# A pre-norm attention and ternary FFN layer: splits of two groups and the ternary weights moved, and the later FFN inputs normalized on ScalarE and transposed by the DMA queue

### Which function is being tuned?

```python
x = L0_attn_x                                   # (8, 512, 128) fp32
# attention on layernorm(x), per batch of 512 tokens
qkv = einsum('bsd,fd->bsf', layernorm(x), W) + b
attn = softmax(einsum('bik,bjk->bij', q, k) / 128, axis=1)   # over i
x = x + einsum('bij,bjk->bik', attn, v)
# FFN with ternary weights on layernorm(x), each linear divides its input by its rms
h = gelu(ternary_linear(layernorm(x), w_up))    # 128 -> 512, exact gelu
x = x + ternary_linear(h, w_down)               # 512 -> 128
```

### Which lines change?

Six things, by place:

- Groups 0 and 7 are no longer split. Their `p_head`, `p_rest`, `v_head` and `v_rest` are gone, and a new `weigh_whole` multiplies all four blocks in fp32, 16 products for each group. Group 0's runs in TensorE's body 1, group 7's in two halves, in bodies 8 and 9. The probabilities have two whole buffers, so `exp` waits for `pv_done` two steps back where it waited for `plo_pool`.
- `ternary(0)` moves from VectorE's body 0 to body 7, `ternary(1)` behind the attention loop; `halve_ternary` on GpSimd behind apply_norm(10).
- Small moves at the start: xn of step 1 is shared by VectorE and GpSimd, token_stats(2) comes before it, x_rest(1) after the first maximum, one `compare_below` after apply_norm(2); each token_stats and combine_stats of steps 4 to 6 runs a body later.
- apply_norm(10) moves from VectorE to GpSimd. project_up(9) no longer has transposes(10) ahead of it.
- From step T_DMA = 11 on, xn is made by ScalarE (`apply_norm`, four activations of 128 columns with a scale and a bias for each token, which GpSimd's `norm_columns` makes), rounded to fp16 by ScalarE (`xn_head`, xs_hi), the rest is taken by GpSimd (`xn_rest`, xs_lo), and SyncE issues two DMA transposes which write xT_hi and xT_lo in SBUF. For these five steps TensorE's transposes, ScalarE's x_head and VectorE's x_rest are gone; project_up waits for the DMAs (`xT_moved`).
- xT_hi and xT_lo have three buffers instead of two.

The core of the diff:

```diff
+    T_DMA = A_END + 3
...
-            for g in range(GROUPS):
-                sp.wait_ge(x3_ready, g + 1)
-                sp.dma_start(out_v[g], x[:, g, :]).then_inc(stored, 16)
+            for n in range(T_DMA, B_END + 3):
+                if n < B_END:
...
+                    sp.wait_ge(xs_hi_ready, n - T_DMA + 1)
+                    sp.dma_start_transpose(xT_hi[:, n % 3, :].rearrange("p (t k) -> p t k", t=TILES),
+                                           xs_hi[:, n % 2, :]).then_inc(xT_moved[n % 3], 16)
+                    sp.wait_ge(xs_lo_ready, n - T_DMA + 1)
+                    sp.dma_start_transpose(xT_lo[:, n % 3, :].rearrange("p (t k) -> p t k", t=TILES),
+                                           xs_lo[:, n % 2, :]).then_inc(xT_moved[n % 3], 16)
+                g = n - T_DMA
+                if g < GROUPS:
+                    sp.wait_ge(x3_ready, g + 1)
+                    sp.dma_start(out_v[g], x[:, g, :]).then_inc(stored, 16)
...
+            def apply_norm(n):
+                u = n % 2
+                act.wait_ge(column_ready, n - T_DMA + 1)
...
+                for t in range(TILES):
+                    last = nc.scalar.activation(xn[:, u, t * D:(t + 1) * D], x[:, n % GROUPS, t * D:(t + 1) * D],
+                                                ACT.Identity, bias=shift[:, u, t:t + 1], scale=gain[:, u, t:t + 1])
+                last.then_inc(xn_act, 1)
...
+                nc.scalar.copy(xs_hi[:, n % 2, :], xn[:, n % 2, :]).then_inc(xs_hi_ready, 1)
...
             for s in range(A_END, B_END):
-                if A_END < s < B_END - 1:
-                    x_head(s + 1)
                 gelu(s, 0)
                 gelu(s, 1)
                 gelu(s, 2)
                 h_head(s, 0)
                 h_head(s, 1)
+                if s == A_END + 1:
+                    x_head(s + 1)
                 gelu(s, 3)
                 h_head(s, 2)
                 h_head(s, 3)
+                if A_END < s and s + 2 < B_END:
+                    apply_norm(s + 2)
+                    xn_head(s + 2)
...
             for s in range(A_END + 1, B_END):
                 if s + 2 < B_END:
-                    apply_norm(s + 2)
+                    norm_columns(s + 2)
                 root_meansq(s - 1)
                 if s + 3 < B_END:
                     roots(s + 3)
+                if s + 2 < B_END:
+                    xn_rest(s + 2)
...
-                if s == 0:
-                    token_stats(s + 3)
-                    combine_stats(s + 3)
-                    token_stats(s + 4)
-                    ternary(0)
-                    ternary(1)
...
+            def weigh_whole(s, tiles):
...
+                for t in tiles:
+                    for j in range(TILES):
+                        p = prob[:, s % 2, j, t * P:(t + 1) * P]
+                        last = nc.tensor.matmul(psO[:, t, :], p, v_s[:, s % 2, j, :], start=(j == 0),
+                                                stop=(j == TILES - 1))
...
-            pe.wait_ge(tern_ready, 2)
-            pe.wait_ge(half_ready, 1)
             transposes(A_END + 1)
+            pe.wait_ge(tern_ready, 1)
             project_up(A_END)
+            weigh_whole(A_END - 1, range(0, 2))
             for s in range(A_END + 1, B_END):
-                if s + 1 < B_END:
-                    transposes(s + 1)
                 project_up(s)
                 if s == A_END + 1:
-                    weigh_values(A_END - 1)
+                    transposes(s + 1)
                 sum_squares(s - 1)
...
                 project_down(s - 1)
+                if s == A_END + 1:
+                    weigh_whole(A_END - 1, range(2, TILES))
```

More of the change, by code:

```diff
@@ L190, in build @@
         xlo_ready = sem("xlo_ready")
+        gain_ready = sem("gain_ready")
+        column_ready = sem("column_ready")
+        xn_act = sem("xn_act")
+        xs_hi_ready = sem("xs_hi_ready")
+        xs_lo_ready = sem("xs_lo_ready")
+        xT_moved = [sem(f"xT_moved{i}") for i in range(3)]
         k_done = sem("k_done")
@@ L229, in dve_tiles, with moved, splits @@
             if n == 1:
-                return range(0, TILES)
-            if n == A_END - 1:
-                return range(0, TILES)
-            return range(0, TILES) if n == A_END + 2 else range(0)
+                return range(0, 2)
+            return range(0, TILES) if n == A_END - 1 else range(0)
+        def moved(n):
+            return 32 * sum(1 for m in range(T_DMA, n + 1) if m % 3 == n % 3)
+        def splits(s):
+            return max(0, min(s, A_END - 2))
         def pool_tiles(n):
@@ L354, in _ @@
                     exp(s, j)
-                for j in range(P_SPLIT):
-                    p_head(s, j)
+                if 0 < s < A_END - 1:
+                    for j in range(P_SPLIT):
+                        p_head(s, j)
                 x_head(s + 2)
-                v_head(s)
+                if 0 < s < A_END - 1:
+                    v_head(s)
             for s in range(A_END, B_END):
-                if A_END < s < B_END - 1:
-                    x_head(s + 1)
                 gelu(s, 0)
@@ L433, in _ @@
             roots(1)
+            apply_norm(1)
             pool.wait_ge(thresholds_ready, 1)
             compare_below(0)
-            compare_below(1)
             roots(2)
             apply_norm(2)
+            compare_below(1)
             for s in range(A_END):
                 if s >= 1:
-                    for j in range(P_SPLIT):
-                        p_rest(s - 1, j)
+                    if s >= 2:
+                        for j in range(P_SPLIT):
+                            p_rest(s - 1, j)
                     if s + 2 < A_END:
@@ L448, in _ @@
                         roots(s + 3)
-                if s == 1:
-                    halve_ternary()
-            for j in range(P_SPLIT):
-                p_rest(A_END - 1, j)
+            apply_norm(A_END + 2)
+            halve_ternary()
             roots(A_END + 3)
@@ L664, in _ @@
                 maximum(s, 0)
+                if s == 0:
+                    x_rest(1)
                 maximum(s, 1)
@@ L673, in _ @@
                 exp_bias(s, 1)
-                if s > 0:
+                if s == A_END - 1:
+                    ternary(0)
+                if s > 3:
                     combine_stats(s + 3)
@@ L677, in _ @@
                     apply_norm(s + 2)
+                elif s > 3:
+                    token_stats(s + 4)
                 elif s > 0:
-                    token_stats(s + 4)
+                    token_stats(s + 3)
                 if s + 1 < A_END:
@@ L693, in _ @@
             norm_reciprocal(A_END + 2)
-            apply_norm(A_END + 2)
-            v_rest(A_END - 1)
             combine_stats(A_END + 3)
+            ternary(1)
             h_rest(A_END, 0)
@@ L712, in _ @@
                 h_rest(s, 2)
+                if s == A_END + 1:
+                    x_rest(s + 1)
                 if s + 3 < B_END:
@@ L787, in weigh_values @@
                         nc.tensor.matmul(psO[:, t, :], lo, v_hi[:, u, j, :], start=False, stop=False)
-                    last = nc.tensor.matmul(psO[:, t, :], prob32[:, u, t * P:(t + 1) * P], v_s[:, u, P_SPLIT, :],
+                    last = nc.tensor.matmul(psO[:, t, :], prob[:, u, P_SPLIT, t * P:(t + 1) * P], v_s[:, u, P_SPLIT, :],
                                             start=False, stop=True)
                 last.then_inc(pv_done, 1)
+            def weigh_whole(s, tiles):
+                pe.wait_ge(exp_done, TILES * (s + 1))
+                pe.wait_ge(vs_ready, s + 1)
+                if s >= 1:
+                    pe.wait_ge(x2_ready, s)
+                for t in tiles:
[3 more added lines that the diff above has]
+                                                stop=(j == TILES - 1))
+                if TILES - 1 in tiles:
+                    last.then_inc(pv_done, 1)
             def project_up(s):
                 g = s - A_END
-                pe.wait_ge(xlo_ready, s + 1)
+                if s < T_DMA:
+                    pe.wait_ge(xlo_ready, s + 1)
+                else:
+                    pe.wait_ge(xT_moved[s % 3], moved(s))
                 for c in range(FC):
@@ L863, in _ @@
                 project_values(s)
-                if s >= 1:
+                if s == 1:
+                    weigh_whole(0, range(TILES))
+                elif s > 1:
                     weigh_values(s - 1)
```

107 lines of the change are left out of this document (67 added, 40 removed).

### What does the profiler show before the change?

The page is one execution under the profiler, slowest core; times in us unless marked ns, Lnnn a source line. Parts: engine busy times, 40 slices in busy tenths (PEclk is TensorE's granted clock), DMA queues, the critical chain, the costliest instruction groups (busy, mean ns, idle before and its releaser), DMA issues.

```text
span 139.2 us, 3469 instructions
## 1 busy us (share of the span) xinstructions
PE 120.0 (86%) x1233; PEld 87.6 (63%) x1233; DVE 119.8 (86%) x421; ACT 91.2 (66%) x195; POOL 92.5 (66%) x149
## 2 busy tenths in 40 slices
PE   5895981999999999999979549999898989999770
PEld 1242540767869495956849224997876869788660
DVE  2998999989989898999987898089999999998933
ACT  3273295695959597885939999508494949669100
POOL 2459729889797998798898943417768698430330
PEclk9999999999999999999999965899999999999999
DMA  4990000000000000000000000000202102021022
GB/s 141 302 365 3 2 0 0 5 0 0 7 0 2 0 5 0 0 2 5 0 0 0 0 0 5 0 0 5 78 7 75 44 32 80 0 82 75 0 80 75
DMA packets 2897, 5.14 MB, mean 37 GB/s; under 512 B 448, under 2 KB 576, under 8 KB 2880
## 3 DMA queue, kind: packets, MB, share of 16 engines
q1 hardware_dynamic: 2736, 4.92, 9.9%
q10 hardware_dynamic: 144, 0.00, 0.1%
HBM read 2.82 MB, written 2.10 MB: 35 GB/s over the span
## 4 chain that ended last, share of the span: by engine, by line
DVE 42%; ACT 22%; issue 15%; POOL 9%; PE 7%; DMA 2%; DVEq 0%; POOLq 0%; ACTq 0%
ACT prob L317 11%; DVE psQ L525 9%; ACT p_hi L323 7%; DVE bn L470 5%; DVE xT_lo L501 5%; POOL rms L425 4%; DVE h_lo L567 4%; DVE x L594 3%; DVE xn L495 2%; DVE v_lo L545 2%; DMA x<-in_x 2%; POOL xn L404 2%; DVE mv L483 2%; DVE on_diag L578 2%; DVE tern L513 2%
## 5 line engine op out<-in xcount | busy, mean ns | idle before, releaser
L410 POOL TENSOR_TENSOR p_lo<-prob,p_hi 128x512 f16<-128x512 f32 x24 | 27.9, 1190 | 4.8 <-ACT p_hi L323 4.8
L317 ACT ACTIVATE prob<-psS,nbias,scl 128x512 f32<-128x512 f32 x32 | 24.5, 775 | 5.6 <-DVE nbias L530 5.6
L404 POOL TENSOR_SCALAR xn<-x,nmean,rstd 128x128 f32<-128x128 f32 x50 | 22.1, 455 | 8.4 <-DVE rstd L560 7.4
L567 DVE SCALAR_TENSOR_TENSOR h_lo<-h_hi,psS 128x512 f16<-128x512 f16 x32 | 20.7, 679 | 0.7 <-ACT h_hi L339 0.5
L525 DVE TENSOR_REDUCE psQ<-psS 128x1 f32<-128x512 f32 x32 | 20.6, 688 | 0.0
L785 PE MATMUL psO<-v_hi,p_hi 128*128 128x128 f16 x96 | 18.3, 223 | 1.1 <-DVE v_lo L545 1.0
L425 POOL TENSOR_TENSOR rms<-meansq,p_half 128x4 f32<-128x4 f32 x8 | 8.1, 1006 | 16.3 <-DVE on_diag L578 16.3
L332 ACT ACTIVATE psS<-psS 128x512 f32<-128x512 f32 x32 | 17.8, 599 | 1.4 <-PE psS L802 1.4
L786 PE MATMUL psO<-v_lo,p_hi 128*128 128x128 f16 x96 | 18.1, 222 | 0.0
L787 PE MATMUL psO<-v_hi,p_lo 128*128 128x128 f16 x96 | 18.1, 222 | 0.0
L339 ACT ACTIVATE h_hi<-psS 128x512 f16<-128x512 f32 x32 | 17.7, 623 | 0.0
(11 more groups left out here) (119 smaller groups left out, 342.0 us busy)
## 6 DMA issues: line engine op xcount, KB each, us to landing
x<-in_x SPq DMA_DIRECT2D x8, 256.0 KB, 5.1
out<-x SPq DMA_DIRECT2D x8, 256.0 KB, 2.0
ffn_w<-in_w_up_t SPq DMA_DIRECT2D x1, 256.0 KB, 4.4
ffn_w<-in_w_down_t SPq DMA_DIRECT2D x1, 256.0 KB, 4.6
w_nat<-in_w SPq DMA_DIRECT2D x1, 192.0 KB, 2.9
b_col<-in_b_cols ACTq DMA_DIRECT2D x1, 1.5 KB, 3.1
```

The costliest lines, as they stand in the source:

```text
L317: nc.scalar.activation(out, psS[j][:, :], ACT.Exp, bias=nbias[:, j:j + 1], scale=scl[:, EXP_SCALE:EXP_SCALE + 1], accum_out=psums[:, j:j + ...
L404: last = nc.gpsimd.tensor_scalar(xn[:, u, t * D:(t + 1) * D], x[:, n % GROUPS, t * D:(t + 1) * D], nmean[:, u, t:t + 1], rstd[:, u, t:t + ...
L410: nc.gpsimd.tensor_tensor(p_lo[:, s % 2, j, :], prob[:, j, :], p_hi[:, s % 2, j, :], ALU.subtract).then_inc(plo_pool, 1)
L567: nc.vector.scalar_tensor_tensor(out=h_lo[:, s % 2, c, :], in0=h_hi[:, s % 2, c, :], scalar=-1.0 / S_H, in1=psS[c][:, :], op0=ALU.mult, op ...
```

### What were the times without the change?

| what | us |
|---|---|
| median of 3 runs (141.54 to 141.92) | 141.78 |
| the profiled execution, its own time | 140.96 |
| its span, first to last instruction | 139.2 |
| busy in the span: PE / DVE / ACT / POOL | 120.0 / 119.8 / 91.2 / 92.5 |
| mean granted TensorE clock | 0.975 |

### Did it help?

Run time went down by 5.2%.

The changed kernel took **134.82 us**, the kernel before 141.66 in the same comparison: a ratio of 0.9484, with a 95% interval from 0.9381 to 0.9586, so it is 5.2% faster (one of its four executions took 407.96 us, for a reason that isn't known, and is in the median but not in the ratio; the others took 133.03 to 134.85). The forecast was 135.5 in a range from 132.8 to 143.0. The profiled execution took 134.85, its span 133.1.

The account below looks back on a forecast made before the run. TensorE was taken to bound attention bodies, VectorE FFN bodies, with idling and a halved clock between. Leads of 2.5 (start) and 3.8 (gelu(15)) sum to 6.3: 141.78 - 6.3 = 135.5 us, range 132.8 to 143.0.

Parts of the forecast that it names:

- The transition: Between attention and FFN: TensorE's idle time shrinks from 2.9 to 0.8, full clock kept, gelu(10) 4.0 us earlier.
- The FFN loop: From project_up(s) to project_up(s+2): two bodies last at least 9.6 us + L; gelu(15) 3.8 us earlier in all.
- L: FFN, a DMA transpose's time from issue to landing: taken as 3.0 us; beyond 2.1 each us costs 2 in the whole.
- ScalarE's body: FFN bodies: ScalarE would need 5.85 us, setting the body if the transposed parts were always there in time.
- Rival 1: At project_up(12) and project_up(14): the DMA becomes the bound, L is 7, 143.5 us; chance 0.20 with its neighbourhood.
- The start: Start of the attention: divide_values(0) 3.4 us earlier, transposes(3) 2.6 earlier, 2.5 of it counted as lead.
- gives nothing more: TensorE bounds: Start: removing group 0's p_head casts (1.66 us) and its p_rest on GpSimd was to add no gain.
- Rival 3: Start: the lead is lost, as fp32 products in a row cost more or exponentials come no earlier; 138.0 us, chance 0.08.
- The 0.8 by which the forecast put the median above the profiled execution: Whole kernel: the median of the runs was taken as 0.8 us above the profiled execution.
- Rival 2: Between the halves: the clock falls all the same, costing about 3.5 us, 139.0 us; chance 0.12.

Follow-up runs that it names:

- e7: Changed kernel with the transition undone: group 7 split, xn of step 10 on VectorE, transposes(10) ahead of project_up(9); 138.69 us, ratio 0.9794.
- e4: Changed kernel with one more DMA transpose per step from 11 on, xs_lo into an unused buffer, project_up waiting for it too; 137.51 us, ratio 0.97.
- e10: Changed kernel with group 0 split again, the ternary products left where the change put them; 136.27 us, ratio 0.9641.
- c0: The changed kernel run and profiled a second time, no edit; 133.16 us, ratio 0.9411, span 131.5.
- e6: Changed kernel with both ternary products back at the end of VectorE's body 0; 134.18 us, ratio 0.9484.
- e5: Changed kernel with each group's store issued between the two DMA transposes of the next step; 133.41 us, ratio 0.9458.
- e9: Changed kernel with no store issued before the last DMA transpose; 133.01 us, ratio 0.9441.
- e8: Changed kernel with combine_stats and roots of step s+3 earlier and one of four xn tiles on GpSimd from step 11; 132.64 us, ratio 0.9411.

### Why was the prediction right in its sum, and where it missed?

**The transition** went by the forecast's steps. From transposes(3), gelu(8) was to come after 49.45 and came after 49.38; project_up(9) after 52.2, came after 52.31; project_up(10) after 61.1, came after 60.60. TensorE idled 1.37 ahead of project_up(9), not 0.8, without losing the clock. e7 shows the mechanism from the other side. The forecast's 4.0 was 0.5 short, mostly because the second half of the fp32 product took 1.84 (85.90 to 87.74) and not 2.2, as below.

**The FFN loop** was sized well. The forecast had 9.6 us from project_up(s) to the issue of xT_lo(s+2), and L of 3.0. The rows have 9.54 (87.74 to 97.28) and 9.56 (100.68 to 110.24), with an L of 3.40 and 2.88 up to project_up. With 5.31 from project_up(14) to project_up(15) (5.25 in the forecast) that makes the stage 30.69 where 30.45 was forecast. The path is the forecast's too: GpSimd starts the roots 6.21 behind project_up(10) (93.95), where the forecast had combine_stats done at 6.05. ScalarE's body was mis-sized by 0.25: 6.10 for 5.85, since the four activations took 1.7 (92.24 to the cast at 93.95) where 1.2 was assumed, against 0.2 to 0.3 saved in the rest. That didn't enter the sum, as the DMA loop bounds both pairs of bodies. Rival 1 didn't come: L stayed far under its 7. e4 shows that the loop has no slack to take a longer L: one more issue in each step costs 3.4.

On the price of a transpose the Trainium skill was cited with two pages. "VectorE: DVE Perf Modes", section "The three transpose paths", would give 5.2 us for four blocks in a row, the estimate made from it ahead of the run; at the forecast's 2 us for each us of L that is 139.9, between the forecast and rival 1's 143.5. It doesn't hold here: the trace has a median of 2.4 to 2.6 from issue to landing for all four, 1.2 of it the issue. In landing time the trace agrees with "Advanced Engine Details and Errata", section "X-Bar Transpose (TRN2)", that such transposes are as fast as regular DMAs: the stores landed in 2.3, though with twice the bytes, 256 KB for 128 KB.

**The start** missed in two steps. First, the size of a term: 16 fp32 products were put at 16 x 0.27 + 0.19 = 4.5; they took 3.62 (23.52 to 27.14), 0.226 each with the hand-over to the transposes. The 0.27 was the distance from an fp32 product to the next one of another kind, not that of a stream. Second, a cause: the sentence that removing the p_head of group 0 and its p_rest on GpSimd "gives nothing more: TensorE bounds". TensorE didn't bound there, it waited 2.87, and behind the ternary products stood a second wait: x_head(2) behind ScalarE's casts. With the ternary products gone but the casts still there (e10), project_keys(2) starts 1.2 later than in c0; with the casts gone but the ternary products back (e6), 0.9 later. Of the 3.4 by which divide_values(0) was to move, the forecast gave 0.9 to the earlier exponentials, which came (1.0), and the rest to the ternary products and a token_stats, with nothing for the casts. It still came to 20.8 for project_keys(2), and c0 has 20.94. That agreement is luck: the change took out both waits, so the wrong split between them doesn't show in the time.

The price of the ternary products depended on the group 0 split too: 2.29 beside p_lo, 1.38 without it. The Trainium skill says in "SBUF", section "Who interferes with whom", that a VectorE instruction with two SBUF inputs contends with a GpSimd instruction that reads SBUF. The rows agree: the ternary product reads two SBUF tensors, p_lo suffered as well (three took 4.21 in the kernel before, from 20.68, and 3.38 in e10), and so did the two small instructions in e6.

**Rival 3** didn't occur: the fp32 products in a row were cheaper, and the exponentials came earlier. In the first profile 1.3 of the lead was lost all the same, but to TensorE's early products, which no step of the forecast looked at. In c0 they are nearly as before (0.25 later), and the lead in the span is 7.7, not 6.3. That the median fell within 0.7 of the forecast is luck, owed to this: 0.9 to 1.1 more at the start and 0.5 more in the transition stand against 1.3 lost ahead of them. The 0.8 by which the forecast put the median above the profiled execution was missing as well (134.85 and 134.82). The next six runs of the same kernel had a median of 133.16, 2.3 under the forecast and near the low end of its range. **Rival 2** didn't occur: the clock stayed at 1.00 from project_up(9) to project_up(10).

Open: why a low transpose lands in 2.4 at one time and in 3.1 to 4.5 at another; and why TensorE runs its early products at the lower rate for longer in some executions. Beyond e5 and e9 neither was tried.

### What carries over to other kernels?

When an instruction is taken out of a chain, look for the second wait right behind it, and price the parts of a change with one of them undone each, since two parts can each look like the whole gain. A transfer in a loop over two bodies costs its latency times the number of bodies that wait for it: write the loop as a fixed part plus the landing time, compare it with the busiest engine's bodies, and shorten the fixed part (an order of three calls here) before doubting the transfer. Work moved off a full engine helps only as far as the next one has room: here VectorE's 6.3 became ScalarE's 6.1, and then, with a tile moved on to GpSimd, GpSimd's 6.15, or 5.75 once its wait was gone.

### What did the runs show of the hardware?

- A DMA transpose of 128x512 fp16 keeps SyncE for 1.2 us at its issue (1.74 and over 2 at times), a store of 256 KB for 0.58; the landing is 2.4 to 2.6 after the issue in the median. In the changed kernel's first profile it took up to 3.4 for xT_lo and 4.3 for xT_hi, and up to 4.5 for xT_lo in e7.
- Sixteen fp32 products of 128x128 in a stream cost 0.226 us each. An activation of 128x128 with a scale and a bias for each partition costs 0.43 (four from 92.24 to 93.95), where one of 128x512 (gelu) costs 0.48 to 0.52 from one start to the next.
- Two ternary products on VectorE took 2.29 us beside GpSimd's p_lo and 1.38 without it; three p_lo took 4.21 where the ternary products overlapped them and 3.38 in e10 without. In e6 two small GpSimd instructions took 0.60 each beside the ternary products, 0.19 and 0.20 in c0 without.
- At the start of an execution the first eight warm-up products took 3.59 us in the changed kernel's first profile, 3.60 in the kernel before and 3.56 in c0. The next three took between 0.81 and 1.49, and the five ahead of project_keys(0) 1.24 or 1.78, for the same instructions at a granted clock of 1.00 in the records. The 1.78 stands only in the first profile, where project_keys(0) came 1.3 later than before; e8 had 1.49 for the three, but 1.24 for the five, and project_keys(0) at 10.46.
- Behind TensorE's idle 2.00 in an FFN body its granted clock was 1.00, and behind the idle 3.28 between the halves in e7 it was 0.50. In the kernel before, 2.87 of idling at 21 us left it at 1.00 (from 24.30 to 30.00), while 2.88 between the halves was followed by 0.50, so the length of the idle time alone doesn't tell them apart.
